# w as the weights of the projection, eight fields of turned x streaming past it, and the result turned back

### Which function is being tuned?

```python
# r_inputs: (512, 40, 64) float32, w: (64, 64) float32
I, J = np.triu_indices(40, k=1)          # the 780 pairs i < j
xw = jnp.einsum('bfd,de->bfe', inputs, w)
p = xw[:, I, :] * inputs[:, J, :]
y = p.reshape(B, -1)                      # (512, 49920) float32
```

### Which lines change?

Groups now have eight fields. For all but the first eight fields, w is the weights: two matmuls of a group (one for each half of the partitions) stream four turned pairs of fields, 512 columns, past w, so that the result comes out turned. ScalarE copies it to the new buffer `xwT_sb`, TensorE turns it back with four transposes, and ScalarE copies that into `xw_sb`. The first eight fields still use turned x as the weights, in two parts of four fields, each in two sides. The chunks, the slots and the stores are the same; removed functions are those of the listing above.

```diff
@@ -9,8 +9,8 @@
 P = 128
 BANK = 512
 PAIR = 2
-GROUP = 4
-EARLY_GROUPS = 2
+GROUP = 8
+EARLY_PART = 4
 DMA_DONE = 16
 LINE = 256
@@ -43,9 +43,12 @@
                         for n in range(tiles * groups)]
+    later_groups = [(t, g) for t in range(tiles) for g in range(groups)][1:]
     x_rows = x.rearrange("(p t) f d -> p (t f d)", t=tiles)
     out_rows = out.rearrange("(p t) c -> p (t c)", t=tiles)
-    early = EARLY_GROUPS * GROUP * dim
+    early = GROUP * dim
     with ExitStack() as ctx:
         def sbuf(name, shape):
@@ -62,10 +65,14 @@
         x_sb = sbuf("x_sb", [P, tiles * row])
         xw_sb = sbuf("xw_sb", [P, row])
         xT_sb = sbuf("xT_sb", [P, 2, GROUP // PAIR, P])
+        xwT_sb = sbuf("xwT_sb", [P, 2, GROUP // PAIR, P])
         products = [sbuf(f"products{s}", [P, slot_pairs[s] * dim]) for s in range(SLOTS)]
         xT_ps = [psum(f"xT_ps{n}", [P, GROUP // PAIR, P]) for n in range(2)]
-        xw_ps = [psum(f"xw_ps{n}", [P, PAIR, BANK]) for n in range(2)]
+        xwT_ps = [psum(f"xwT_ps{n}", [P, GROUP // PAIR, P]) for n in range(2)]
+        xw_ps = [psum(f"xw_ps{n}", [P, GROUP // PAIR, P]) for n in range(2)]
+        first_ps = psum("first_ps", [P, PAIR, BANK])
...
@@ -74,11 +81,15 @@
...
         slot_free = [sem(f"slot_free{s}") for s in range(SLOTS)]
@@ -110,110 +121,127 @@
         @block.tensor
         def _(pe):
...
+            def turn_first_part(part):
+                for k in range(EARLY_PART // PAIR):
+                    at = (part * EARLY_PART + k * PAIR) * dim
+                    last = nc.tensor.transpose(xT_ps[part][:, k, :], x_sb[:, at:at + P], ident[:, :])
+                last.then_inc(first_turned, 1)
+            def project_first_side(part, side):
+                d_rows = slice(side * dim, (side + 1) * dim)
+                for pair in range(EARLY_PART // PAIR):
+                    last = nc.tensor.matmul(first_ps[:, side, pair * dim:(pair + 1) * dim],
+                                            xT_sb[d_rows, part, pair, :], w_twice[d_rows, :], start=True, stop=True)
+                last.then_inc(first_projected, 1)
+            def first_group():
+                turn_first_part(0)
+                turn_first_part(1)
+                pe.wait_ge(first_turned_copied, 1)
                 for side, landed in enumerate(w_landed):
                     pe.wait_ge(landed, DMA_DONE)
+                    project_first_side(0, side)
+                pe.wait_ge(first_turned_copied, 2)
+                for side in range(PAIR):
+                    pe.wait_ge(first_ready, side + 1)
+                    project_first_side(1, side)
+            def turn(n):
+                t, g = later_groups[n]
+                for k in range(GROUP // PAIR):
+                    at = t * row + (g * GROUP + k * PAIR) * dim
+                    last = nc.tensor.transpose(xT_ps[n % 2][:, k, :], x_sb[:, at:at + P], ident[:, :])
+                last.then_inc(turned, 1)
+            def project(n):
+                pe.wait_ge(turned_copied, n + 1)
+                for side in range(PAIR):
                     d_rows = slice(side * dim, (side + 1) * dim)
...
+                    last = nc.tensor.matmul(xwT_ps[n % 2][d_rows, :, :], w_twice[d_rows, :], xT_sb[d_rows, n % 2, :, :],
+                                            start=True, stop=True)
                 last.then_inc(projected, 1)
...
+            def turn_back(n):
+                pe.wait_ge(projected_copied, n + 1)
+                for k in range(GROUP // PAIR):
+                    last = nc.tensor.transpose(xw_ps[n % 2][:, k, :], xwT_sb[:, n % 2, k, :], ident[:, :])
+                last.then_inc(turned_back, 1)
+            def x_of_group(n):
+                if n == 0:
+                    pe.wait_ge(x_first_late_landed, DMA_DONE)
+                elif later_groups[n] == (1, 0):
+                    pe.wait_ge(x_second_landed, DMA_DONE)
+                elif later_groups[n] == (2, 0):
+                    pe.wait_ge(x_rest_landed, DMA_DONE)
             pe.wait_ge(ident_ready, 1)
...
+            pe.wait_ge(x_first_early_landed, DMA_DONE)
+            first_group()
+            x_of_group(0)
+            turn(0)
+            for n in range(len(later_groups)):
+                if n + 1 < len(later_groups):
+                    x_of_group(n + 1)
+                    turn(n + 1)
+                project(n)
+                if n > 0:
+                    turn_back(n - 1)
+            turn_back(len(later_groups) - 1)
         @block.scalar
         def _(act):
...
+            def copy_first_turned(part):
+                act.wait_ge(first_turned, part + 1)
+                nc.scalar.copy(xT_sb[:, part, 0:EARLY_PART // PAIR, :],
+                               xT_ps[part][:, 0:EARLY_PART // PAIR, :]).then_inc(first_turned_copied, 1)
+            def copy_first_projected(part, side):
+                act.wait_ge(first_projected, part * PAIR + side + 1)
+                nc.scalar.copy(
+                    xw_sb[:, part * EARLY_PART * dim:(part + 1) * EARLY_PART * dim].rearrange(
+                        "p (pair side e) -> p side pair e", side=PAIR, e=dim)[:, side, :, :],
+                    first_ps[:, side, 0:EARLY_PART // PAIR * dim].rearrange("p (pair e) -> p pair e", e=dim)
+                ).then_inc(first_ready, 1)
+            def copy_turned(n):
+                act.wait_ge(turned, n + 1)
+                nc.scalar.copy(xT_sb[:, n % 2, :, :], xT_ps[n % 2][:, :, :]).then_inc(turned_copied, 1)
+            def copy_projected(n):
+                act.wait_ge(projected, n + 1)
+                nc.scalar.copy(xwT_sb[:, n % 2, :, :], xwT_ps[n % 2][:, :, :]).then_inc(projected_copied, 1)
+            def copy_back(n):
+                t, g = later_groups[n]
+                act.wait_ge(turned_back, n + 1)
                 if t > 0:
                     act.wait_ge(chunk_ready, group_last_chunk[(t - 1) * groups + g] + 1)
...
+                nc.scalar.copy(xw_sb[:, g * GROUP * dim:(g + 1) * GROUP * dim].rearrange("p (k c) -> p k c", c=P),
+                               xw_ps[n % 2][:, :, :]).then_inc(xw_ready, 1)
             for h, landed in enumerate(w_landed):
...
+            copy_first_turned(0)
+            copy_first_turned(1)
+            for part in range(GROUP // EARLY_PART):
+                for side in range(PAIR):
+                    copy_first_projected(part, side)
+            copy_turned(0)
+            for n in range(len(later_groups)):
+                if n + 1 < len(later_groups):
+                    copy_turned(n + 1)
+                copy_projected(n)
+                if n > 0:
+                    copy_back(n - 1)
+            copy_back(len(later_groups) - 1)
         @block.vector
         def _(dve):
@@ -225,7 +253,9 @@
                     dve.wait_ge(slot_free[slot], DMA_DONE * (c // SLOTS))
                 for t, i, start in chunk:
                     if t == 0 and i < PAIR:
-                        dve.wait_ge(side_ready, i + 1)
+                        dve.wait_ge(first_ready, i + 1)
+                    elif t == 0 and i == EARLY_PART:
+                        dve.wait_ge(first_ready, PAIR * PAIR)
                     elif (t > 0 or i > 0) and i % GROUP == 0:
                         dve.wait_ge(xw_ready, t * groups + i // GROUP)
```

More of the change, by code:

```diff
@@ L76, in rec_pair_products @@
         x_rest_landed = sem("x_rest_landed")
+        first_turned = sem("first_turned")
+        first_turned_copied = sem("first_turned_copied")
+        first_projected = sem("first_projected")
+        first_ready = sem("first_ready")
         turned = sem("turned")
         turned_copied = sem("turned_copied")
-        side_projected = sem("side_projected")
-        side_ready = sem("side_ready")
         projected = sem("projected")
+        projected_copied = sem("projected_copied")
+        turned_back = sem("turned_back")
         xw_ready = sem("xw_ready")
@@ L123, in project_first @@
                 for side, landed in enumerate(w_landed):
                     pe.wait_ge(landed, DMA_DONE)
-                    d_rows = slice(side * dim, (side + 1) * dim)
[L126 to L138, removed]
-                last.then_inc(projected, 1)
@@ L141, in first_tile @@
[L141 to L159, removed]
@@ L161, in _ @@
-            pe.wait_ge(ident_ready, 1)
[L162 to L167, removed]
+                    project_first_side(0, side)
[3 more added lines that the diff above has]
+                    project_first_side(1, side)
@@ L178, in copy_projected @@
+            def copy_projected(n):
[4 more added lines that the diff above has]
+                act.wait_ge(turned_back, n + 1)
                 if t > 0:
                     act.wait_ge(chunk_ready, group_last_chunk[(t - 1) * groups + g] + 1)
[L181 to L210, removed]
+                nc.scalar.copy(xw_sb[:, g * GROUP * dim:(g + 1) * GROUP * dim].rearrange("p (k c) -> p k c", c=P),
+                               xw_ps[n % 2][:, :, :]).then_inc(xw_ready, 1)
```

(5 more changed lines are left out.)

### What does the profiler show before the change?

How to read it: one execution, slowest core, us unless ns; L and a number is a source line. 1 busy time by engine, 2 the same in 40 slices (tenths; PEclk the granted TensorE clock), 3 DMA queues, 4 the chain that set the end, 5 groups by cost and what they waited for, 6 DMA issues and landing times.

```text
span 255.1 us, 1139 instructions
## 1 busy us (share of the span) xinstructions
PE 67.3 (26%) x400; PEld 50.1 (20%) x400; DVE 218.8 (86%) x156; ACT 28.3 (11%) x82; POOL 0.7 (0%) x6
## 2 busy tenths in 40 slices
PE   3899720222452205053720222503000000000000
PEld 2677510111331103032410121302000000000000
DVE  0999999999999999999999999999999999920000
ACT  3344110010310101012111010103000000000000
POOL 1000000000000000000000000000000000000000
DMA  7999999999999999999999999999999999999994
GB/s 270 451 355 416 451 433 435 441 407 467 407 457 408 456 401 479 406 429 434 448 399 460 436 438 417 415 478 413 415 453 434 422 451 424 409 479 421 413 444 197
DMA packets 4053, 107.58 MB, mean 422 GB/s; under 512 B 592, under 2 KB 592, under 8 KB 720
## 3 DMA queue, kind: packets, MB, share of 16 engines
q1 hardware_dynamic: 3888, 107.48, 98.3%
q10 hardware_dynamic: 160, 0.03, 0.1%
HBM read 5.28 MB, written 102.24 MB: 421 GB/s over the span
## 4 chain that ended last, share of the span: by engine, by line
DVE 84%; DMA 2%; issue 2%; DVEq 0%; SPq 0%
DVE products L235 84%; DMA x_sb<-x_dram 2%; DVEq L50 0%; SPq L90 0%; DVEq L228 0%
## 5 line engine op out<-in xcount | busy, mean ns | idle before, releaser
L235 DVE TENSOR_TENSOR products<-xw_sb,x_sb 128x2496 f32<-128x2496 f32 (+12 forms) x156 | 218.8, 1480 | 6.3 <-DMA x_sb<-x_dram 6.3
L137 PE MATMUL xw_ps<-w_twice,xT_sb 64*128 64x64 f32 x312 | 43.4, 430 | 103.4 <-ACT xT_sb L173 103.3
L137 PEld LDWEIGHTS xw_ps<-w_twice,xT_sb 64*128 64x128 f32 x312 | 36.9, 320 | 115.9 <-ACT xT_sb L173 111.0
L181 ACT COPY xw_sb<-xw_ps 128x256 f32<-128x256 f32 x39 | 14.7, 376 | 139.0 <-DVE products L235 128.8
L117 PE MATMUL xT_ps<-ident,x_sb 128*128 128x128 f32 x80 | 26.1, 442 | 3.6 <-DMA x_sb<-x_dram 3.6
L173 ACT COPY xT_sb<-xT_ps 128x256 f32<-128x256 f32 x40 | 15.2, 380 | 4.0 <-PE xT_ps L117 3.7
L117 PEld LDWEIGHTS xT_ps<-ident,x_sb 128*128 128x128 f32 x80 | 12.3, 209 | 7.6 <-issue 3.6
L127 PE MATMUL xw_ps<-w_twice,xT_sb 64*128 64x64 f32 x8 | 2.2, 431 | 1.5 <-DMA w_twice<-w_dram 1.5
L127 PEld LDWEIGHTS xw_ps<-w_twice,xT_sb 64*128 64x128 f32 x8 | 1.9, 320 | 2.1 <-DMA w_twice<-w_dram 1.7
L173 ACT ACT_TABLE_LOAD x1 | 1.3, 1283 | 1.9 <-issue 1.9
L189 ACT COPY xw_sb<-xw_ps 128x128 f32<-128x128 f32 x2 | 0.5, 266 | 3.1 <-PE xw_ps L127 3.1
## 6 DMA issues: line engine op xcount, KB each, us to landing
out_dram<-products SPq DMA_DIRECT2D x3, 5088.0 KB, 25.4
out_dram<-products SPq DMA_DIRECT2D x2, 5120.0 KB, 25.2
out_dram<-products SPq DMA_DIRECT2D x2, 4992.0 KB, 27.2
out_dram<-products SPq DMA_DIRECT2D x2, 4960.0 KB, 17.3
out_dram<-products SPq DMA_DIRECT2D x2, 4896.0 KB, 17.6
out_dram<-products SPq DMA_DIRECT2D x2, 4672.0 KB, 24.1
out_dram<-products SPq DMA_DIRECT2D x2, 3840.0 KB, 22.3
out_dram<-products SPq DMA_DIRECT2D x1, 4736.0 KB, 20.3
```

The lines of the kernel that those rows point to most:

```text
L137: last = nc.tensor.matmul(xw_ps[g % 2][:, side, pair * dim:(pair + 1) * dim], xT_sb[d_rows, g % 2, pair, :], w_twice[d_rows, :], start=Tru ...
L181: nc.scalar.copy(xw_sb[:, g * GROUP * dim:(g + 1) * GROUP * dim].rearrange("p (pair side e) -> p side pair e", side=PAIR, e=dim), xw_ps[g ...
L235: last = nc.vector.tensor_tensor(products[slot][:, at:at + later * dim].rearrange("p (j e) -> p j e", e=dim), xw_sb[:, i * dim:(i + 1) * d ...
```

### What were the times without the change?

| what | value |
|---|---|
| time, median of 3 runs | 256.89 us (256.70 to 257.04) |
| the profiled execution's own time | 256.93 us |
| its span, first to last instruction | 255.1 us |
| VectorE busy | 218.8 us (86%) |
| TensorE busy | 67.3 us (26%), 400 matmul passes |
| ScalarE busy | 28.3 us (11%) |
| DMA | 107.58 MB, mean 422 GB/s |
| HBM read, written | 5.28 MB, 102.24 MB |

### What happened to the run time?

The kernel needs nearly the same time, 0.31% less.

The kernel takes 256.15 us after the change (median of 11 runs, 255.97 to 256.50), against 256.89 us (11 runs, 256.70 to 257.04): the ratio is 0.9969, with a 95% interval of 0.9961 to 0.9978. The profiled execution took 256.18 us, its span is 254.4 us (255.1 before).

What follows compares the result with a forecast made beforehand. The prediction took the output stores to bound the kernel, with queues full from the first store. Its terms, 0 at the start, 0 in the stores and 0 at the end, gave 256.9 us, range 256.3 to 257.6.

Steps and rivals of the forecast that it cites:

- bound by its stores: Output stores: queues stay full from the first store at 9.11 us and need 30 us more after VectorE's last product.
- the start keeps its chain: Start: first two transposes, their copy and the projections of sides 0 and 1 stay the same operations in order; 0.
- The copy of side 1: ScalarE at the start: done by 8.78 us for a product at about 9.1 us; over 0.3 us late means slower.
- TensorE and ScalarE have slack: After the start: ScalarE's projection copies were preceded by 139.0 us idle, so the moved work gives VectorE no new wait.
- ready near 17 us: New chain from transposes to last copy: under 8 us from 9.3 us; field 8 isn't needed before 24.5 us.
- only two things: End of the kernel: with the same 102 MB of products, only the first stores' start and the stores' rate could move it.
- the sum: 0 at the start, 0 in the stores, 0 at the end: Whole kernel: the change moves nothing at the start, in the stores or at the end, so 256.9 us.
- The term that was set to 0 in the stores: Output stores: the change in their time, taken as 0 with the same 102 MB of products.
- The forecast of no change: Whole kernel: 256.9 us, with a chance of 0.71 to stay within 0.2%, 0.14 for faster and 0.15 for slower.
- new addresses of the buffers: Output stores: a way to slower, if the moved buffers slow the stores by 0.4%, giving 257.9 us.
- the lost instruction fetch: DMA engines, rival named with the experiments: one 16 KB fetch fewer gives the gain, about 1.3 us of one engine.
- TensorE and ScalarE disturb the stores less: Output stores, rival named with the experiments: the gain comes from less disturbance by the two engines' traffic; no chance given.

### Why was the prediction wrong?

The main cause of the gain is the number of instructions that the core executes. The end of the kernel is the end of the slowest of the 16 DMA engines that carry the stores, and one of them, the last before the change, loses 2.2 to 2.3 ns for every instruction that the core executes, on TensorE and on GpSimd alike. The change takes the page's count from 1139 to 803, and 336 x 2.2 ns are the 0.74 us that were measured. Instructions with hardly any work in them do the same: 198 one-column memsets on the idle GpSimd, put into the kernel after, raised it from 256.15 to 256.61 us. In that trace the delays of this DMA engine grew from 1.50 to 1.94 us, while the two instruction fetches that came with the memsets lay on other engines. And leaving out 160 of TensorE's records in the kernel before lowered it from 256.91 to 256.55 us.

Point by point:

- That the kernel is bound by its stores, with VectorE done 30 us before the end, was right, and holds after the change: a mean rate of 432 GB/s and a share of 1.00 between 27 and 127 us in both profiles.
- That the start keeps its chain was right: ScalarE's copy of the first side begins at 5.93 us (5.92 before). The first product began 0.35 us later in the profiled execution, when x landed, and no more than 0.2 us of that shows at the end: the DMA engines still had x to load, and ten of them end by 252.05 us before and by 252.22 us after. The copy of side 1 (fields 1 and 3 of the first four), named as a way to slower if it came over 0.3 us late, began 0.45 us later (8.96 us, before 8.51), when w landed, and was done at 9.22 us, still 0.13 us before VectorE's second product.
- That TensorE and ScalarE have slack was right. The estimate that the first group that is turned back is ready near 17 us was met: its copy runs from 16.53 to 17.12 us. TensorE's granted clock, which was 1.00 (2.4 GHz) all through before, was 0.50 (1.2 GHz) in long stretches after, as from 40 to 60 us and from 150 us on; no cost of it shows, as the only wait of VectorE for data is the one for x at the start, before and after.
- The step that failed is the list of what could move the end: "only two things", the start of the stores and their rate, and so "the sum: 0 at the start, 0 in the stores, 0 at the end". The rate was read as a mean over 16 engines. The last store is done when its slowest engine is, and a mean doesn't show that one. In the profile before, ten engines end by 252.05 us and the last at 254.13 us; it was this one that moved, to 253.40 us, while the mean rate stayed. The mean share of 0.89 in the last 30 us only hinted at engines that were done before the others, and it is 0.89 after the change too.
- The term that was set to 0 in the stores measured -0.74 us, 0.3% of the time. The forecast of no change (256.9 us) was too high by that, and the lower bound of its range (256.3 us) by 0.15 us.
- The other way to slower that was named, new addresses of the buffers, has no effect that shows: with an unused tile that moves the products to the new addresses, and nothing else, the kernel before took 256.88 us.

Of the rivals, the lost instruction fetch is the nearest. A 16 KB fetch does hold the DMA engine that carries it (0.92 to 0.97 us, and 0.37 to 0.41 us in the packet after it), but the three of before fell on three different engines, which ended at 253.15 to 253.40 us, ahead of the last one. The Trainium skill, Runtime: NRT & Kernel Launch, section Instruction fetch mechanics, states that instructions are refilled in blocks of 16 KiB; the packets of 16,384 bytes on one instruction queue agree, while those that came with the memsets, on another, have 8,192. After the change the lagging engine (253.40 us) has come level with one that carries a fetch (253.41 us), so still fewer instructions should gain less, if they leave that fetch in place. That was not tried.

With 990 memsets in place of the 198, eight fetches of 8 KB came along and the kernel took 258.42 us: its last engine, at 255.62 us, was one that carries such fetches, and the lagging one ended at 255.40 us. That TensorE and ScalarE disturb the stores less isn't needed to explain the gain: with the 198 memsets both do what they do after the change, and the time rose all the same.

Why one DMA engine pays for instructions is open. The Trainium skill, NOTIFIC — Programmer's Manual, section 1.2 (The design, and what it trades), states that an engine event is reported as a record of sixteen bytes, written to a ring in ordinary memory. A record for each instruction, written by a path that this DMA engine shares, would fit a cost that goes by the number of instructions, alike for TensorE's matmuls and one-column memsets; no run here shows that path. All times here come from executions of which spans were recorded, so it is also open whether an execution without any records would show the cost.

### What carries over to other kernels?

When a kernel ends with a long store, what counts is when the slowest of the DMA engines is done, and a mean DMA share of 1.00 hides it: look at how far the last engine ends behind the rest. There, differences of some tenths of a per cent can come from the plain number of instructions, on engines with all the slack one could wish for; before an address, a clock or a data path is credited with such a gain, add idle instructions and see whether the time moves back, and on which DMA engines the instruction fetches lie that come with them. Fewer, larger instructions (two matmuls of 512 columns and four turns in place of eight matmuls of 64 columns: 16 records in place of 32) pay here even where TensorE isn't waited for.

### What did the runs show of the hardware?

One of the 16 DMA engines takes 2.0 to 3.0 ns longer for each instruction that the core executes, in packets that are 4 to 80 ns too long (2.26 us in all before, 1.50 us after); the others show no such delay, but for the packet behind an instruction fetch. The Trainium skill, DMA: Bandwidth & Descriptors, section Latency and other measured facts, states that two of the 16 engines are usually slower in traces; here it is one, by 2.1 us of 252 us before, and its lag goes by the instruction count. A fetch of 16 KB takes 0.92 to 0.97 us of one engine in the middle of the stores, before and after, and the next packet there is 0.37 to 0.41 us longer; one of 8 KB takes 0.31 us. The 6 KB shift of the product slots changed nothing that could be measured.
